# One block for the join and the experts, with nine idle TensorE products ahead of the first expert rows

### What does this kernel compute?

```python
# gnn and mixer first; then, per node:
xn2 = layernorm(x1)
gate_logits = xn2 @ gate_w + gate_b                  # (6250, 16)
topk_vals, topk_idx = jax.lax.top_k(gate_logits, 2)
topk_w = softmax(topk_vals)
h = relu(einsum('bsh,ehf->bsef', xn2, w1) + b1)      # 256 -> 512, expert e
expert_out = einsum('bsef,efh->bseh', h, w2) + b2    # 512 -> 256
moe = sum(topk_w * take(expert_out, topk_idx))
out = x1 + layernorm(xn2 + moe) * gamma + beta
```

### Which lines change?

Both blocks become one. The names of the expert block move up, SyncE, TensorE, ScalarE, VectorE and GpSimd go on with the expert code where their join code ends, and semaphores (`plan_ready`, `sent`, `filled`, `b1_kept`) order what the block boundary ordered. SyncE issues the weights of expert tiles 0 and 1 as soon as `plan` is there, ahead of the wait for the scatters and the fill rows; the rows of tiles 0 to 3 come behind that wait, then the weights of tile 2. Before, the rows came first and all three weights after them. TensorE does nine products of 128x128 by 128x512, whose result nobody reads, between the turn of the plan and the turn of the first expert rows. The buffers of w2 are dealt out in another order.

```diff
                 def before(i):
...
                         for e in range(EXPERTS):
                             at = sp.snap(regs[e], min_val=0, max_val=NULL_ROW - P)
                             sp.dma_start(slots_x[bass.ds(at, P), :], fill[:, :]).then_inc(filled, 16)
+                        (rows and weights as they were)
+                        sp.wait_ge(plan_ready, 1)
+                        sp.wait_ge(x1_ready, TILES + 2)
+                        for s in range(2):
+                            weights(s, s)
+                        for i in range(G):
+                            sp.wait_ge(sent[i], 32 * GROUPS + COUNTED)
                         sp.wait_ge(filled, 16 * (EXPERTS + 1))
+                        for s in range(4):
+                            rows(s, s)
+                        weights(2, 2)
...
                         for q in range(3):
                             m = pe.transpose(bank[7][0:1, q * P:(q + 1) * P], plan_col[:, q:q + 1], ident[:, :])
                         m.then_inc(plan_turned, 1)
+                        (turn, hidden, down and step as they were)
+                        pe.wait_ge(js_in, 112)
+                        for _ in range(WARM):        # WARM = 9
+                            pe.matmul(bank[5][:, :], ident[:, :], b2_bc[:, 0:2 * C], start=True, stop=True)
+                        turn(0, 0)
+                        turn(1, 1)
+                        for i in range(4):
+                            step(0, i)
...
+                        act.wait_ge(plan_ready, 1)
+                        act.wait_ge(b1_kept, 1)
+                        with by_two(act, 0, STILES) as s0:
+                            relu(s0, 0)
+                            relu(s0, 1)
...
                         with pool.Fori(0, GROUPS) as g:
                             send(g)
-                        for i in range(G):
-                            pool.wait_ge(sent[i], 32 * GROUPS + COUNTED)
+                        (send and shift_x1 of the experts as they were)
...
                         steps.done(dve.memset(plan[:, :, 3], 0))
-            with ExitStack() as stage:
...
-                with nc.Block() as block:
-                    @block.sync
-                    def _(sp):
...
-                        for s in range(4):
-                            rows(s, s)
-                        for s in range(3):
-                            weights(s, s)
...
+                        dve.sem_inc(plan_ready, 1)
...
-                w2_s = [big[:, 1024 * m:1024 * (m + 1)].rearrange("p (c f) -> p c f", c=4) for m in (2, 3)] + [wq, woutT]
+                w2_s = [big[:, 2048:3072].rearrange("p (c f) -> p c f", c=4), woutT, wq,
+                        big[:, 3072:4096].rearrange("p (c f) -> p c f", c=4)]
```

More of the change, by code:

```diff
@@ L1376, in build @@
                 fill_set, fill_at_set, filled = sem("fill_set"), sem("fill_at_set"), sem("filled")
+                w1_s = [big[:, 0:1024], big[:, 1024:2048], wkvT[:, 0, :], wkvT[:, 1, :]]
+                w1_s = [w.rearrange("p (c f) -> p c f", c=2) for w in w1_s]
+                w2_s = [big[:, 2048:3072].rearrange("p (c f) -> p c f", c=4), woutT, wq,
+                        big[:, 3072:4096].rearrange("p (c f) -> p c f", c=4)]
+                hid = big[:, 4096:5120].rearrange("p (b f s) -> p b f s", b=2, f=4)
+                inT = big[:, 5120:5632].rearrange("p (b c) -> p b c", b=2)
+                res = big[:, 5632:6656].rearrange("p (m c) -> p m c", m=4)
+                in_s = big[:, 6656:6656 + 4 * XROW].rearrange("p (m c) -> p m c", m=4)
+                goal = tmp("goal", [P, 8, 1], I32)
+                w1_got, W1_BASE = x_got[0:4], 32 * GROUPS
+                w2_got = [sem(f"w2_got{m}") for m in range(4)]
+                in_got = [sem(f"in_got{m}") for m in range(4)]
+                in_turned, inT_ready = sem("in_turned"), sem("inT_ready")
+                h_done, h_ready = sem("h_done"), sem("h_ready")
+                y_done, y_ready = sem("y_done"), sem("y_ready")
+                y_out = row_got[G:G + 4]
+                x1_shifted = sem("x1_shifted")
+                plan_ready = sem("plan_ready")
+                WARM = 9
                 def before(i):
@@ L1417, in _, with rows @@
                             sp.dma_start(slots_x[bass.ds(at, P), :], fill[:, :]).then_inc(filled, 16)
-                        sp.wait_ge(filled, 16 * (EXPERTS + 1))
+                        r_reg = sp.alloc_register("row_sp")
+                        plan_regs = [sp.alloc_register(f"plan_sp{q}") for q in range(2)]
+                        def rows(s, m):
+                            sp.load(r_reg, plan[0:1, bass.ds(s, 1), 0:1].rearrange("p a q -> p (a q)"))
+                            r = sp.snap(r_reg, min_val=0, max_val=NULL_ROW)
+                            if not (isinstance(s, int) and s < 4):
+                                sp.wait_ge(inT_ready, s - 1)
+                            sp.dma_start(in_s[:, m, :], slots_x[bass.ds(r, P), :]).then_inc(in_got[m], 16)
@@ new lines, in weights @@
+                        def weights(s, m):
+                            sp.load(plan_regs, plan[0:1, bass.ds(s, 1), 1:3].rearrange("p a q -> p (a q)"))
+                            e = sp.snap(plan_regs[0], min_val=0, max_val=EXPERTS - 1)
+                            other = sp.snap(plan_regs[1], min_val=0, max_val=1)
+                            first = isinstance(s, int) and s < 4
+                            if not first:
+                                sp.wait_ge(h_done, s - 1)
+                            sp.dma_start(w1_s[m][:, :, :], w1[bass.ds(e, 1), :, :].rearrange("a (c p) f -> p (a c) f", p=P),
+                                         cond=other).then_inc(w1_got[m], 16)
+                            if not first:
+                                sp.wait_ge(y_done, s - 1)
+                            sp.dma_start(w2_s[m][:, :, :], w2[bass.ds(e, 1), :, :].rearrange("a (c p) f -> p (a c) f", p=P),
+                                         cond=other).then_inc(w2_got[m], 16)
@@ new lines, in _, with step @@
+                        sp.wait_ge(plan_ready, 1)
[4 more added lines that the diff above has]
+                            sp.wait_ge(sent[i], 32 * GROUPS + COUNTED)
+                        sp.wait_ge(filled, 16 * (EXPERTS + 1))
+                        for s in range(4):
+                            rows(s, s)
+                        weights(2, 2)
+                        def step(s, i):
+                            rows(s + i + 4, i)
+                            weights(s + i + 3, (i + 3) % 4)
@@ L1420, in _ @@
+                        for i in range(4):
+                            step(0, i)
+                        with sp.Fori(1, STILES // 4 - 1) as h:
+                            for i in range(4):
+                                step(h * 4, i)
+                        for s in range(STILES // 4 * 4 - 4, STILES - 3):
+                            if s + 4 < STILES:
+                                rows(s + 4, s % 4)
+                            weights(s + 3, (s + 3) % 4)
                     @block.tensor
@@ L1491, in _, with turn @@
                         m.then_inc(plan_turned, 1)
+                        pe.sem_inc(inT_ready, 2)
+                        pe.sem_inc(h_done, 2)
+                        pe.sem_inc(y_done, 2)
+                        pe.sem_inc(y_ready, 2)
+                        def turn(s, i):
+                            pe.wait_ge(in_got[i % 4], 4 * (s - i) + 16 * (i // 4 + 1))
+                            b = i % 2
+                            for c in range(2):
+                                m = pe.transpose(bank[b][:, c * P:(c + 1) * P], in_s[:, i % 4, c * P:(c + 1) * P], ident[:, :])
+                            m.then_inc(in_turned, 1)
@@ new lines, in hidden @@
+                        def hidden(s, i):
+                            b = i % 2
+                            pe.wait_ge(inT_ready, s + 3)
+                            pe.wait_ge(w1_got[i], 4 * (s - i) + 16 + W1_BASE)
+                            for f in range(FC):
+                                for c in range(2):
+                                    m = pe.matmul(bank[2 + b][:, f * P:(f + 1) * P], w1_s[i][:, c, f * P:(f + 1) * P],
+                                                  inT[:, b, c * P:(c + 1) * P], start=c == 0, stop=c == 1)
+                            m.then_inc(h_done, 1)
@@ new lines, in down, with step @@
+                        def down(s, i):
+                            b = i % 2
+                            pe.wait_ge(h_ready, s + 1)
+                            pe.wait_ge(w2_got[i], 4 * (s - i) + 16)
+                            pe.wait_ge(y_ready, s + 1)
+                            for f in range(FC):
+                                m = pe.matmul(bank[4 + b][:, 0:C], hid[:, b, f, :], w2_s[i][:, f, :], start=f == 0, stop=f == FC - 1)
+                            m.then_inc(y_done, 1)
+                        def step(s0, i):
```

(104 more changed lines are left out.)

### Where does the old version spend its time?

One profiled execution on the slowest core, in us unless ns is written; L12 is line 12 of the kernel. 1 busy time (PEld: TensorE's weight loads), 2 busy tenths in 40 slices (PEclk: granted clock), 3 DMA queues, 4 the chain that ended last, 5 costly groups with the idle time before them and its releaser, 6 DMA issues. The chain is left out here.

```text
span 1763.4 us, 34203 instructions
## 1 busy us (share of the span) xinstructions
PE 1489.2 (84%) x9917; PEld 1206.7 (68%) x9917; DVE 821.6 (47%) x2055; ACT 594.0 (34%) x1620; POOL 1002.7 (57%) x1006
## 2 busy tenths in 40 slices
PE   2796988888885899999999976752799999999977
PEld 1663644545443788887787765541699999999966
DVE  5686444444435655655555267762122222222258
ACT  1683322222222333333332126662233233332343
POOL 4364777777777777777777705555233333333212
PEclk8798999999998999999999988875799999999988
DMA  9666666666665544455554544445757567848375
GB/s 318 214 209 190 172 173 176 177 172 175 176 167 152 135 134 134 134 138 138 137 142 131 152 142 143 153 139 126 242 167 245 177 216 253 281 162 270 118 254 183
DMA packets 180095, 313.67 MB, mean 178 GB/s; under 512 B 24342, under 2 KB 119961, under 8 KB 179632
## 3 DMA queue, kind: packets, MB, share of 16 engines
q0 software_dynamic: 51872, 162.28, 32.7%
q1 hardware_dynamic: 125776, 148.21, 26.1%
q10 hardware_dynamic: 2400, 2.62, 0.5%
HBM read 315.57 MB, written 60.78 MB: 213 GB/s over the span
## 5 line engine op out<-in xcount | busy, mean ns | idle before, releaser
L735 POOL DMA_INDIRECT got<-table,idx x627 | 674.5, 1076 | 209.1 <-issue 148.2
L841 PE MATMUL bank<-got,onehot 128*128 128x264 bf16 x1881 | 294.1, 279 | 68.6 <-DMA got<-table,idx 66.3
L890 PE MATMUL bank<-region,kvz 128*128 128x264 bf16 x2352 | 306.6, 276 | 0.0
L841 PEld LDWEIGHTS bank<-got,onehot 128*128 128x128 bf16 x1881 | 172.2, 98 | 156.7 <-DMA got<-table,idx 98.1
L1926 POOL DMA_INDIRECT moe_d<-region,goal x114 | 112.0, 983 | 291.5 <-DVE region L1906 288.0
L890 PEld LDWEIGHTS bank<-region,kvz 128*128 128x128 bf16 x2352 | 227.1, 98 | 28.6
L1881 ACT ACTIVATE region<-bank,b1T 128x128 f32<-128x128 f32 x456 | 130.4, 369 | 335.0 <-PE bank L1837 335.0
L768 ACT CAST kvz<-bank 128x392 bf16<-128x392 f32 x256 | 124.5, 486 | 282.8 <-PE bank L879 282.0
L1906 DVE TENSOR_TENSOR region<-bank,b_bc 128x256 f32<-128x256 f32 x114 | 48.4, 425 | 328.3 <-PE bank L1847 328.3
L850 PE MATMUL bank<-kvz,region 128*128 128x512 f32 x392 | 180.1, 603 | 6.8 <-DVEq L966 6.4
L1556 POOL DMA_INDIRECT slots_x<-region,slot x98 | 97.8, 998 | 108.0 <-ACT region L1508 64.8
(11 more groups left out here) (286 smaller groups left out, 2070.5 us busy)
## 6 DMA issues: line engine op xcount, KB each, us to landing
region<-in_L_ffn_w SPq DMA_DIRECT2D x116, 512.0 KB
kvz<-in_L_ffn_w SPq DMA_DIRECT2D x112, 512.0 KB
region<-slots_x SPq DMA_DIRECT2D x114, 128.5 KB, 3.4
region<-xnT_d SPq DMA_DIRECT2D x98, 128.0 KB, 2.3
region<-moe_d SPq DMA_DIRECT2D x24, 512.0 KB, 5.2
got<-table,idx POOLq DMA_INDIRECT x627, 3.3
table<-region SPq DMA_DIRECT2D x6, 1386.0 KB, 5.5
xnT_d<-xnT SPq DMA_DIRECT2D x49, 128.0 KB
```

Of the source, the lines that this page charges most:

```text
L735: pool.indirect_dma_start(got[:, i, :, :].rearrange("p q c -> p (q c)"), None, table, bass.IndirectOffsetOnAxis(ap=idx[:, u, i:i + 1], axis=0)
L841: m = pe.matmul(bank[u][:, 0:ROW], onehot[:, i, :], got[:, i, q, :], start=i == 0 and q == 0, stop=i == SLICES - 1 and q == PARTS - 1)
L890: m = pe.matmul(bank[4 + u][:, 0:ROW], pair_counts[u][:, t, :], parts[:, t, q, :], start=t == 0 and q == 0, stop=t == TILES - 1 and q == P ...
```

### How long did it take before?

| | |
|---|---|
| median of three runs | 1762.21 us |
| the profiled execution, its own time | 1764.94 us |
| its span in the profile | 1763.4 us |
| PE busy | 1489.2 us, 84% |
| PEld busy | 1206.7 us, 68% |
| DVE busy | 821.6 us, 47% |
| ACT busy | 594.0 us, 34% |
| POOL busy | 1002.7 us, 57% |
| mean granted TensorE clock | 0.936 |

### What was predicted before the run?

The prediction took TensorE to bound the expert stage, so its first product starting 9.5 to 10 us earlier, by the block-end wait and weights wait less later landing, gave 1762.2 less 10, 1752 us, range 1746 to 1758.

### Faster or slower?

Run time went down by 0.59%.

The changed kernel takes 1755.72 us (median of 18 runs, 1745.42 to 1760.91) against 1763.80 us (1759.18 to 1772.11) for the kernel before, run beside it (median of 18 as well, hence not the 1762.21 us of the three runs). The ratio is 0.9941, 95% interval 0.9927 to 0.9955: 10.4 us less, with an interval of 7.9 to 12.9 us. The profiled execution took 1757.2 us with a span of 1755.5 us, 7.9 us under the span of before.

A forecast was written before the change was run, and what follows sets the result against it.

The forecast's parts named there:

- A gain at the first expert product is a gain of the kernel: Expert stage: TensorE is busy throughout, so what its first product gains in start time the kernel gains; nothing inside changes.
- The 9.5 us that SyncE waited at the block's end would go in full: Ahead of the experts: SyncE's second wait, 9.5 us at the block's end, goes; its first wait, for landing, stays.
- the forecast's 1231 us: SyncE's issue of the first expert rows, expected at about 1231 us, behind the early weights in the same queue.
- the forecast's 1229.6 us: Landing of the scatters and fills ahead of the expert rows, expected at about 1229.6 us.
- The early weights fill a DMA that is full already: Weights of tiles 0 and 1, 2 MB, issued from about 1221 us into a full DMA, end near 1235.5 us.
- the wait of 4 us for weights goes and part of it returns as a later landing: Before the first expert product: the 4 us wait goes, partly becoming later landing, with the rows near 1236 us.
- its slow case: Weights hold back the scatters' small packets and merged code costs 0.1 us per expert tile: about 1764 us.
- the forecast's 1237.3 us: First expert product, expected at 1237 to 1238 us instead of 1247.5: rows near 1236, then about 1.3 to first product.
- The nine idle products are worth nothing, as the clock is back at half when the rows come: TensorE ahead of the experts: warming given nothing; first sixteen products again take 3.75 us.
- the 11 of the forecast: Nine idle products on TensorE right behind the plan, expected at 1216 to 1227 us, then a wait of some 9 us.
- The estimate of 2 us for a clock that is held: TensorE's first expert products: warming would give 2 us if held, but the forecast counted nothing for it.
- Slower, if scatters are held back and the merged code costs each tile 0.1 us: Scatters and 114 expert tiles: strongest way to end slower, 11 us over the tiles; slower by over 1% given 0.03.

### Why was the prediction right, and which of its steps was not?

The forecast was 1752 us, 10 us less, between 1746 and 1758; measured were 1755.7 us, and 10.4 us less by the ratio 0.9941 (7.9 to 12.9 us less). The main cause of the gain is that a block boundary ahead of the experts is gone, and with it 8.06 us in which GpSimd's sequencer drained and every other engine and the DMAs stood still. With the boundary alone taken away (and no idle products) the kernel took 7.4 us less (ratio 0.9958, 0.9933 to 0.9984), and the third expert tile started 33.0 us after the plan was written instead of 39.4. With the early weights alone it gained nothing (1.0005, 0.9989 to 1.0021). With the boundary kept and GpSimd brought to it sooner, its drain ended sooner and the rows were issued 2.1 us sooner. These distances from the plan are of one trace each.

**A gain at the first expert product is a gain of the kernel.** Right. The first product came 8.4 us sooner in the trace, and from it to the end was 516.4 us after and 515.9 before.

**The 9.5 us that SyncE waited at the block's end would go in full, with scatters and fills landing at 1229.6 us.** This is the step that failed. 1229.6 us was when the fills had landed, which is what SyncE's wait shows. GpSimd's waits for the scatters lasted until 1230.8 us, so 1.2 us of the 9.5 were not the boundary's; and with the boundary alone taken away the rows were issued 17.1 us after the plan where the forecast's 1231 us is 14.8, since SyncE saw the last scatter only at 16.5 us. The term measured 6.4 us (rows at 17.1 instead of 23.5), not 9.5. Of the difference of 3.1 us 1.2 are the mistaken landing, and the other 1.9 us are a later landing of the same scatters, 16.5 us after the plan instead of 14.6, for which I have no shown cause; it was 16.7 us too in the kernel where SyncE did the waiting and the boundary stayed. It is no late notice by SyncE, as the data itself moved later: before, the DMA engines were busy to 0.12 in the 14th us after the plan and then silent; with the boundary alone taken away they were busy to 0.39 in the 15th and 0.07 in the 16th (second column from the end; one window of the kernel before, two of the other). The last scatter instruction began 10.6 us after the plan in both.

```profile
1229.23:1230.23 1.00, 0.00 (x0) 0.00 (x0) 0.00 (x0) 0.00 (x0) 0.00 (x0) 0.50 0.12 43
```

```profile
1226.42:1227.42 1.00, 0.00 (x0) 0.00 (x0) 0.00 (x0) 0.00 (x0) 0.00 (x0) 0.50 0.39 107
1227.42:1228.42 1.00, 0.00 (x0) 0.00 (x0) 0.00 (x0) 0.00 (x0) 0.00 (x0) 0.50 0.07 16
```

SyncE's waits for the scatters, with the boundary alone taken away (plan at 1212.4 us) and in the changed kernel (plan at 1215.3):

```profile
L1467 SPq EVENT_SEMAPHORE  x4: 17/28/28, 1226.0 to 1228.9; - x4
```

```profile
L1469 SPq EVENT_SEMAPHORE  x3: 17/28/28, 1231.0 to 1233.8; - x3
```

So in the changed kernel the last scatter was seen 18.5 us after the plan, where the forecast's 1229.6 us is 13.4. Of these 5.1 us 1.2 are the mistaken landing, 1.9 the later landing without a shown cause, and 2.0 came with the early weights.

**The early weights fill a DMA that is full already, so the wait of 4 us for weights goes and part of it returns as a later landing.** Right in kind, and larger than forecast. In the changed kernel the rows were issued 19.1 us after the plan, 2.0 us later than without early weights, and took 3.4 us from issue to the turn instead of 2.3. So 3.1 of the 4.0 us came back in the changed kernel. In two other traces with the same early weights, one without idle products and one with 24, the rows were issued at 20.5 and 20.8 us, so the 2.0 us may as well be 3.7. The forecast put the delay wholly behind the row issue, with 5 us from there to the turn, and held back scatters only in its slow case; most of it fell ahead of the row issue. That is how the first product came 23.8 us after the plan where the forecast's 1237.3 us is 21.1. In the kernel before with early weights alone all of the 4 us and 2 us more came back: the scatters landed 6.2 us later. While scatters and weights were in flight together, the DMA ran full in the changed kernel until the rows were issued (window 1228 to 1234.4 us):

```profile
1228.00:1234.40 6.40, 0.00 (x0) 0.00 (x0) 0.00 (x0) 0.00 (x0) 0.00 (x0) 0.50 1.02 314
```

The Trainium skill, page "DMA: Bandwidth & Descriptors", section "Queues, rings and completion order", says that each DMA engine takes packets in turn from the queues that have work for it. The later landing of GpSimd's scatters behind SyncE's weights agrees with that: 14.6 against 20.8 us after the plan with the boundary kept.

**The nine idle products are worth nothing, as the clock is back at half when the rows come.** Right by the traces; the times of whole kernels neither confirm nor exclude it (ratio 0.9966, 0.9951 to 0.9981, with none, against 0.9941, 0.9927 to 0.9955, with nine). The products took 9.4 us and not the 11 of the forecast, and TensorE then waited 14.2 us and not 9. They ended at 1223.65 us, and in the windows behind them (clock third from the end) it was full, then 0.85 on average, then half, seven us before the rows were issued:

```profile
1223.70:1226.00 2.30, 0.00 (x0) 0.00 (x0) 0.00 (x0) 0.00 (x0) 1.69 (x3) 1.00 1.17 196
1226.00:1228.00 2.00, 0.00 (x0) 0.00 (x0) 0.00 (x0) 0.00 (x0) 1.54 (x2) 0.85 1.06 193
```

The first sixteen products took 3.79 us with them, 3.75 before. The estimate of 2 us for a clock that is held came out too: with 27 idle products, until the rows were there, the sixteen took 2.05 us and the third tile came 1.9 us sooner after the row issue. The Trainium skill, page "TensorE: Matmul & The Clock Gate", Part 1, says that the clock of the array is set to half or to full by how busy it has been; the traces agree, with 1.00 from 1218 to 1223.6 us, under the idle products, and 0.50 from 1228 us until the rows came.

**Slower, if scatters are held back and the merged code costs each tile 0.1 us.** The first half came true, the second did not: 516.4 against 515.9 us over the experts and the sum behind them, where it would have been 11 us more.

The forecast's own subtraction, 1247.5 less 1237 to 1238, gives 9.5 to 10.5 us and not 9.5 to 10; nothing hangs on it.

Why the total came out so near, 10 us forecast and 10.4 by the ratio, although the largest term was 3 us too large: the trace accounts for 7.2 us at the third tile and 7.0 us from the plan to the end of the span, below the 10 forecast. The ratio's 10.4 us has an interval of 2.5 us to either side, and the code ahead of the plan, which is unchanged, placed the plan up to 10 us apart from one trace to the next. The 3 us between trace and ratio are not explained by any row; that the forecast met the measured difference so closely is partly luck. The medians lie farther apart, 1752 forecast and 1755.7 measured, of which 1.6 us is that the kernel before took 1763.8 us and not 1762.2.

### What carries over to other kernels?

A block boundary ends when the last engine has drained, so look at each sequencer's drain there, and not only at the wait of the engine that stood longest: here GpSimd's drain, just behind indirect DMAs, was 8 us where the others had about 1 us or less. Sending loads ahead into a DMA that still works off what the path waits for can move the wait instead of taking it away; here 3.1 of 4.0 us came back in the changed kernel, and more than all of it where the boundary stayed. Warming TensorE gave 1.9 us here only where the idle products ran on until the rows were there. With 3.7 us of idle time left ahead of the rows the clock was lost, so the number of products has to follow the latest arrival.

### What did the runs show of the hardware that was not expected?

- GpSimd's DRAIN after 98 indirect scatters took 8.062 us in two kernels whose boundaries stood 12 us apart, begun in both when all scatters had landed, in one with an idle DMA and in the other with weights still landing. Entered with scatters still queued it took 18.95 us and ended 9.2 us after the last scatter instruction. At the end of the expert stage, after 114 indirect scatters with pauses between them, it took 0.4 us. At the end of the stage with 627 gathers it took 19.8 us (999.4 to 1019.2), entered with gathers still queued, but VectorE came to that boundary only at 1018.4, so a long drain costs only what is left of it when the other engines have come.
- The clock fell 3.8 us after TensorE's last product at the end of the experts before, and 3.7 us after the nine idle products. After the 24 it fell 5.1 us behind the last of them, when TensorE had been at work again on the expert rows for 1.3 us.
